# A macaron layer on eight cores: small vectors loaded as rows, local value product channel-major, orders anew

## The edit

The inverse sums become a step of their own, `B`: VectorE inverts, TensorE spreads the inverses over the 64 channels of each head by products of the broadcast inverses with the identity, and ScalarE copies the result (`inv_wide`). The value products swap their operands, so that their result is channel-major, and VectorE scales it straight into the projection's input. Small vectors (biases, norms' gains, scales of q and k) are loaded as rows; one TensorE transpose (`ROWS`) makes columns of all of them, and one product with a row of ones (`SCALES`) spreads the scales. All five orders are new; their lists of steps, left out below, hold 117 warming products before and 101 after, and 8 loads of ScalarE's function table before and 10 after.

```diff
             def scale_local(step):
 
                 _, s, ph, m = step
-                u, bank, before = PROBS_OF["N", s, ph, m], banks[BANK_OF[step]], PLAIN_BEFORE[step]
+                bank, spread = banks[BANK_OF[step]], inverses_of(step)
+                dve.wait_ge(sems["inverses_copied"], count("inverses_copied", spread))
                 dve.wait_ge(sems["heads_summed"], count("heads_summed", step))
-                if before is not None:
-                    dve.wait_ge(sems["heads_turned"], count("heads_turned", before))
-                nc.vector.reciprocal(prob_inv[:, u], prob_sum[:, u]).then_inc(sems["vector_step"], 1)
-                dve.wait_ge(sems["vector_step"], count("vector_step", step))
-                nc.vector.tensor_tensor(plain[:, PLAIN_OF[step]].rearrange("p (b d) -> p b d", d=LOCAL_D),
-                                        bank[:].rearrange("p (b d) -> p b d", d=LOCAL_D),
-                                        prob_inv[:, u].rearrange("p (b o) -> p b o", o=1).to_broadcast([P, BLOCKS, LOCAL_D]),
-                                        ALU.mult).then_inc(sems["heads_scaled"], 1)
+                nc.vector.tensor_tensor(o_t[set_of(step)][:, :, P * m:P * (m + 1)], bank[:].rearrange("p (c q) -> p c q", c=CHUNKS),
+                                        inv_wide[:, WIDE_OF[spread]], ALU.mult).then_inc(sems["heads_scaled"], 1)
...
+            def invert_sums(step):
...
+                nc.vector.reciprocal(prob_inv[:, u], prob_sum[:, u]).then_inc(sems["inverses_ready"], 1)
...
+            def copy_inverses(step):
...
+                nc.scalar.activation(inv_wide[:, WIDE_OF[step]], bank[:].rearrange("p (c q) -> p c q", c=CHUNKS),
+                                     ACT.Copy).then_inc(sems["inverses_copied"], 1)
...
+            def spread_inverses(step):
+                bank, u = bank_for(step), PROBS_OF[("N",) + step[1:]]
+                pe.wait_ge(sems["inverses_ready"], count("inverses_ready", step))
+                for c in range(CHUNKS):
+                    for odd in range(2):
+                        h, r0 = 2 * c + odd, LOCAL_D * odd
+                        last = nc.tensor.matmul(bank[r0:r0 + LOCAL_D, P * c:P * (c + 1)],
+                                                prob_inv[:, u, h:h + 1].to_broadcast([P, LOCAL_D]), ident[:],
+                                                start=True, stop=True)
+                last.then_inc(sems["inverses_spread"], 1)
...
             def values(step):
...
-                    for h in range(LOCAL_HEADS):
-                        for half in range(2):
+                    for c in range(CHUNKS):
+                        for half, odd in ((0, 0), (0, 1), (1, 0), (1, 1)):
                             of_window = (val if half else between)[a][:, m]
+                            h, r0, at = 2 * c + odd, LOCAL_D * odd, P * c + WINDOW * half
                             q0, d0 = P * h + WINDOW * half, LOCAL_D * h
-                            last = nc.tensor.matmul(bank[WINDOW * half:WINDOW * (half + 1), d0:d0 + LOCAL_D],
-                                                    turned[:, u, q0:q0 + WINDOW], of_window[:, d0:d0 + LOCAL_D],
-                                                    start=True, stop=True)
+                            last = nc.tensor.matmul(bank[r0:r0 + LOCAL_D, at:at + WINDOW], of_window[:, d0:d0 + LOCAL_D],
+                                                    turned[:, u, q0:q0 + WINDOW], start=True, stop=True)
...
                 elif group == "scales":
                     for m, name in enumerate(("L0_ffn_q_scale", "L0_ffn_k_scale")):
-                        for l in range(LAYERS):
-                            src = a[name][l:l + 1].to_broadcast([P, LOCAL_D])
-                            sp.dma_start(qk_scale[:, m, l], src).then_inc(scales_loaded, 16)
+                        sp.dma_start(scale_row[:, P * m:P * (m + 1)],
+                                     a[name].rearrange("(o l) d -> o (l d)", o=1)).then_inc(scales_loaded, 16)
...
-                elif group == "b":
-                    for l in range(LAYERS):
-                        for m in range(2 * HC):
-                            at, rows = w1_cols(m)
-                            sp.dma_start(b1[0:rows, l, m:m + 1],
-                                         a["L0_ffn_b1"][l, at:at + rows].rearrange("(p o) -> p o", o=1)).then_inc(b_loaded, 16)
...
-                    w = ("bq", "bk").index(group)
-                    sp.wait_ge(pads_cleared, 1)
-                    for j in range(P // PAD_D):
-                        src = a[f"L0_attn_{group}"][PAD_D * j:PAD_D * (j + 1)].rearrange("(c d) -> d c", d=FULL_D)
-                        for b in range(len(PARTS)):
-                            at = PAD_D * j + FULL_D * b
-                            sp.dma_start(bias_qk[at:at + FULL_D, w], src).then_inc(bias_loaded, 16)
...
+                if kind == "ROWS":
+                    pe.wait_ge(rows_loaded, 16 * N_ROWS)
+                    n = ROWS_BK + CHUNKS
+                    last = nc.tensor.transpose(bank[:, 0:n], vectors[:], ident[0:n, 0:n])
+                if kind == "SCALES":
+                    pe.wait_ge(scales_loaded, 2 * 16)
+                    pe.wait_ge(rows_cleared, 1)
+                    last = nc.tensor.matmul(bank[:, 0:T], one_row[:], scale_row[:], start=True, stop=True)
...
```

More of the change, by code:

```diff
@@ L64 @@
 PLAIN = 2
+WIDE = 2
 INVERSES = 4
@@ L78 @@
     ("table", 1)] + [(f"w1_{x}", 1) for x in ("scaled", "hi", "lo")] + [(f"wf_{x}", 0) for x in ("scaled", "hi", "lo")]
-LOADS = ("x", "x_second", "entry_q", "entry_k", "entry_v", "rope", "scales", "w1", "ln", "qkv_second", "wf", "out_first",
-         "out_second", "b", "f", "bq", "bk")
+LOADS = ("x", "x_second", "entry_q", "entry_k", "entry_v", "rope", "scales", "w1", "rows", "qkv_second", "wf", "out_first",
+         "out_second", "wof")
 ENTRY = LOADS[2:5]
@@ new lines @@
+V.0.5.0.1.0 Y.0.5.6.0.0 V.0.5.1.1.0 LNT.1.4.1.1.0 Y.0.5.8.0.0 Y.0.5.10.0.0 Y.0.5.7.0.0 QF.1.4.0.1.0 QF.1.4.2.1.0
+QF.1.4.1.1.0 QF.1.4.3.1.0 V.0.5.3.1.0 V.0.5.2.1.0 OT.0.6.0.1.0 STATE.0.6.0.1.0 SPLIT.0.6.0.0.0 Q.0.6.0.1.0
+VALF.1.4.0.1.0 VAL.0.6.0.1.0 Q.0.6.1.1.0 Q.0.6.2.1.0 Y.1.5.3.0.0 Y.1.5.0.0.0 Q.0.6.3.1.0 Y.1.5.4.0.0 Y.1.5.5.0.0
+Y.1.5.2.0.0 Y.1.5.9.0.0 Y.1.5.1.0.0 Y.1.5.11.0.0 Y.1.5.10.0.0 V.1.5.1.1.0 Y.1.5.7.0.0 Y.1.5.6.0.0 V.1.5.0.1.0
+Y.1.5.8.0.0 R.0.6.0.1.0 R.0.6.1.1.0 V.1.5.3.1.0 V.1.5.2.1.0 OT.1.6.0.1.0 X.0.7.1.1.0 R.0.6.3.1.0 R.0.6.2.1.0
@@ L215 @@
+LNT.1.10.0.1.0 W1.1.10.0.1.0 W1.1.10.1.1.0 W1.1.10.2.1.0
 """
 DVE_TEXT = """
[L217 to L220 removed]
@@ L271 @@
+XADD.1.10.0.0.0
 """
@@ L362, in sums_of, with inverses_of @@
     return ("V",) + unit[1:]
+def inverses_of(unit):
+    return ("B",) + unit[1:]
 def released(step):
@@ L376, in weights_of @@
     kind, _, ph, n = step
+    if kind == "FOLD" and part == 0:
+        return [ROWS]
     if kind in ("Q", "VAL") and part == 0:
@@ L399, in weights_of @@
         if what == "table" and m > 0:
-            return made(("table", 0))
+            return made(("table", 0)) + [SCALES]
+        if what == "table":
+            return [SCALES]
+        if what in ("w1_scaled", "wf_scaled"):
+            return [ROWS]
     return []
@@ L486 @@
 VALUES_OF, VALUES_BEFORE = turns(ACT_ORDER, lambda x, part: x[0] == "VALF", lambda x: x, VALUES_FULL)
-PLAIN_OF, PLAIN_BEFORE = {}, {}
-for slots, before in (turns(DVE_ORDER, lambda x, part: x[0] == "V" and part == 1, lambda x: x, PLAIN),
-                      turns(ACT_ORDER, lambda x, part: x[0] == "V" and part == 1, lambda x: x, PLAIN)):
-    PLAIN_OF.update(slots)
-    PLAIN_BEFORE.update(before)
+WIDE_OF, WIDE_BEFORE = turns(ACT_ORDER, lambda x, part: x[0] == "B", lambda x: x, WIDE)
+PLAIN_OF, PLAIN_BEFORE = turns(ACT_ORDER, lambda x, part: x[0] == "V" and part == 1, lambda x: x, PLAIN)
 def ahead(text, kind):
@@ L663, in macaron @@
         wof = sb("wof", [P, C])
-        lng = sb("lng", [P, LAYERS])
-        lnb = sb("lnb", [P, LAYERS])
-        b1 = sb("b1", [P, LAYERS, 2 * HC])
+        vectors = sb("vectors", [ROWS_BK + CHUNKS, P])
+        columns = sb("columns", [P, ROWS_BK + CHUNKS])
+        b1 = columns[:, 0:ROWS_B2].rearrange("p (l m) -> p l m", l=LAYERS)
+        b2, lng, lnb = [columns[:, n:n + LAYERS] for n in (ROWS_B2, ROWS_G, ROWS_LB)]
+        bias_v = columns[:, ROWS_BV:ROWS_BV + 1]
+        bias_qk = [columns[:, n:n + CHUNKS] for n in (ROWS_BQ, ROWS_BK)]
+        one_row = sb("one_row", [1, P])
+        scale_row = sb("scale_row", [1, T])
+        out_row = sb("out_row", [1, C])
         b1f = sb("b1f", [P, LAYERS, 2 * HC])
-        b2 = sb("b2", [P, LAYERS])
         bof = sb("bof", [P, C])
         neg_half = sb("neg_half", [P, LOCAL_HEADS])
-        bias_v = sb("bias_v", [P, 1])
-        bias_qk = sb("bias_qk", [P, 2, CHUNKS])
         low_rows = sb("low_rows", [P, 2])
@@ L746, in macaron @@
         wf_loaded = sem("wf_loaded")
-        bias_loaded = sem("bias_loaded")
-        b_loaded = sem("b_loaded")
```

(86 more changed lines are left out.)

314 lines of the change are left out of this document (160 added, 154 removed).

## What the kernel has to compute

```python
def _layer(x, wqkv, qs, ksc, wo, lg, lb, w1, b1, w2, b2):       # twice in each _ffn
    q, k, v = split(shift_token(x) @ wqkv)                      # 8 heads of 64
    q, k = rotary_xpos(l2norm(q) * qs, l2norm(k) * ksc)
    o = local_attention(q, k, v)     # windows of 64, each looks at itself and the one before
    x = x + o @ wo
    h = layernorm(shift_token(x)) * lg + lb
    a, g = split(h @ w1 + b1)                                   # 341 each
    return x + (a * gelu(g)) @ w2 + b2
...
x = x + 0.5 * _ffn(_layernorm(x))                               # two layers
x = x + _attn(_layernorm(x))         # full causal attention, 16 heads of 8, with bq, bk, bv, bo
x = x + 0.5 * _ffn(_layernorm(x))                               # the same two layers again
```

## Baseline

| what | value |
|---|---|
| median of 3 runs | 265.56 us (265.38 to 266.36) |
| time of the profiled execution | 266.22 us |
| span of its slowest core | 264.4 us |
| TensorE busy, of the span | 91% |
| VectorE, ScalarE, GpSimd busy | 76%, 67%, 48% |
| TensorE's share of the chain that ended last | 47% |
| VectorE's, ScalarE's share of it | 22%, 13% |
| granted TensorE clock, slowest core | 0.980 |

### Profiler output for the unedited kernel

The page is one execution under the profiler, slowest core; times in us unless marked ns, Lnnn a source line. Parts: engine busy times, 40 slices in busy tenths (PEclk is TensorE's granted clock), DMA queues, the critical chain, the costliest instruction groups (busy, mean ns, idle before and its releaser), DMA issues.

```text
span 264.4 us, 6723 instructions; the slowest of 8 cores (259.9 to 264.4 us)
## 1 busy us (share of the span) xinstructions
PE 240.8 (91%) x2475; PEld 175.2 (66%) x2475; DVE 201.2 (76%) x446; ACT 177.7 (67%) x527; POOL 127.3 (48%) x153
## 2 busy tenths in 40 slices
PE   6679899999999999998999999699999889999984
PEld 2446677877667777766545656378879566777862
DVE  6899996579999636799666549889754899975452
ACT  2449999937799794532924495569984459998520
POOL 2789998817999035103000109878210489951010
PEclk9999999999999999999959999979999999999999
DMA  5755240000201100000000000010200010110001
GB/s 125 150 130 130 60 139 4 0 2 0 62 21 24 43 0 2 0 4 0 0 2 2 1 2 0 11 31 24 62 0 2 1 39 4 42 43 0 2 0 40
DMA packets 10684, 7.98 MB, mean 30 GB/s; under 512 B 4722, under 2 KB 8348, under 8 KB 10652
## 3 DMA queue, kind: packets, MB, share of 16 engines
q1 hardware_dynamic: 10652, 7.55, 12.3%
HBM read 4.14 MB, written 0.26 MB: 17 GB/s over the span
## 4 chain that ended last, share of the span: by engine, by line
PE 47%; DVE 22%; ACT 13%; issue 10%; POOL 5%; DMA 2%; POOLq 0%; SPq 0%; ACTq 0%; DVEq 0%
PE bank L1487 9%; PE bank L1624 5%; ACT probs L1096 4%; PE bank L1664 4%; PE bank L1552 4%; DVE parts L1394 4%; PE bank L1576 4%; PE bank L1714 3%; PE bank L1595 3%; DVE h_lo L1383 3%; PE bank L1695 3%; POOL sums L962 2%; DVE sums L1402 2%; PE bank L1534 2%; ACT squares L1163 2%
## 5 line engine op out<-in xcount | busy, mean ns | idle before, releaser
L962 POOL TENSOR_TENSOR sums<-sums,neg_half 128x8 f32<-128x8 f32 x32 | 54.2, 1694 | 2.7
L954 POOL TENSOR_TENSOR rstd<-rstd,neg_half 128x2 f32<-128x2 f32 x14 | 10.2, 729 | 92.1 <-DVE rstd L1343 91.9
L1096 ACT ACTIVATE probs<-bank,neg_max 128x128 f32<-128x128 f32 x128 | 45.6, 400 | 1.0 <-DVE neg_max L1279 0.8
L1394 DVE TENSOR_TENSOR parts<-bank,rope 128x1024 f32<-128x1024 f32 x32 | 38.6, 1215 | 2.0 <-ACT squares L1163 1.9
L1720 PE MATMUL unread<-zeros 128*128 128x512 bf16 x117 | 37.0, 401 | 2.0 <-POOL ident L943 2.0
L1096 ACT ACTIVATION_READ_ACCUMULATOR probs<-bank,neg_max 128x1 f32 x128 | 30.6, 239 | 0.0
L1487 PE MATMUL bank<-wqkv_hi,h_hi 128*128 128x512 f32 x48 | 22.0, 459 | 7.4 <-DVE h_lo L1383 6.0
L1163 ACT ACTIVATE squares<-bank 128x512 f32<-128x512 f32 x32 | 19.0, 608 | 13.4 <-PE bank L1487 13.2
L1279 DVE TENSOR_REDUCE neg_max<-bank 128x4 f32<-128x512 f32 x32 | 21.2, 685 | 5.6 <-PE bank L1552 5.4
L1402 DVE TENSOR_REDUCE sums<-squares 128x8 f32<-128x512 f32 x32 | 21.4, 678 | 2.0 <-ACT squares L1163 1.9
L1576 PE MATMUL bank<-ident,probs 128*128 128x128 f32 x128 | 19.3, 278 | 1.8 <-ACT probs L1096 1.1
(11 more groups left out here) (159 smaller groups left out, 614.0 us busy)
## 6 DMA issues: line engine op xcount, KB each, us to landing
between<-val SPq DMA_DIRECT2D x24, 128.0 KB, 2.3
raw_qkv<-in_L_ffn_wqkv_dram SPq DMA_DIRECT2D x3, 256.0 KB, 4.4
raw_qkv<-in_L_ffn_wqkv_dram SPq DMA_DIRECT2D x1, 768.0 KB, 6.1
raw_w<-in_L_ffn_w_dram SPq DMA_DIRECT2D x2, 341.0 KB, 3.8
wo<-in_L_ffn_wo_dram SPq DMA_DIRECT2D x2, 256.0 KB
x_sb<-in_L_attn_x_dram SPq DMA_DIRECT2D x2, 128.0 KB, 3.3
rope<-in_rope_dram SPq DMA_DIRECT2D x1, 256.0 KB, 4.7
w<-in_L_ffn_w_dram SPq DMA_DIRECT2D x2, 128.0 KB
```

The lines of the kernel that those rows point to most:

```text
L962: nc.gpsimd.tensor_tensor(sums[:, u], sums[:, u], neg_half[:], ALU.pow).then_inc(sems["norms_ready"], 1)
L1096: last = nc.scalar.activation(probs[:, u, row], bank[:, P * n:P * (n + 1)], ACT.Exp, bias=neg_max[:, u, row:row + 1], accum_out=prob_sum[: ...
L1394: nc.vector.tensor_tensor(parts[:, u].rearrange("p o (h d) -> p o h d", d=LOCAL_D), bank[:].rearrange("p (o h d) -> p o h d", o=1, d=LOCAL ...
```

## On the chip

Slower: a run takes 2.0% more time than it did.

| what | before | after |
|---|---|---|
| median of the timed runs | 265.47 us (264.21 to 266.36) | 270.65 us (270.19 to 271.38) |
| ratio, with its 95% interval | 1 | 1.0201 [1.0154, 1.0249] |
| time of the profiled execution | 266.22 us | 270.19 us |
| span of its slowest core | 264.4 us | 268.4 us |
| TensorE busy, one core each whose records are complete | 238.0 us in 261.3 | 246.2 us in 267.7 |

What follows compares the result with a forecast made beforehand. The prediction took TensorE to bound the kernel, busy for 91% of the span. Its sum was 265.6 + 1.6 (TensorE's load) - 4.6 (shorter edges) - 1.5 (loads by rows) = 261.1 us; it predicted 261.0 us, range 256.0 to 267.0.

Steps and rivals of the forecast that it cites:

- TensorE bounds the kernel: Whole span: TensorE is busy for 91% of it and leads the chain that ended last with 47%.
- Spreading costs 6.7 us more than the transposes: Local value path: per unit, spreading about 1.08 us for transposes of 0.66 us; 0.42 us more in each of 16 units.
- The fear that they would not (1.8 us a unit): Local value path: spread products don't overlap in pairs, take 1.8 us and stay on the path; chance of slower 0.14.
- Its 269 us: Whole kernel, strongest way to the other side: 11 us more of TensorE work against the gains gives about 269 us.
- the gains as counted: Output projection edges and entry: 4.6 us from the shorter way, 1.5 us from loads by rows.
- 16 warming products fewer return 5.1 us: New orders: 101 warming products in place of 117, priced at 37.0 us for 117, return 5.1 us.
- TensorE's load grows by 1.6 us: TensorE, whole span: 6.7 us more for spreading less 5.1 us of warming products, about 1.6 us.
- The way from scaling to output projection is 1.35 us shorter at eight edges: Four local phases, two streams: projection starts 0.15 us after scaling, 1.35 us earlier; under half counted, 4.6 us.
- the 10.8 us that the prediction had for them: Scaling to output projection: what all eight edges would give if all were bare, 10.8 us.
- Loads by rows gain 1.5 us at the entry: Entry: loads by rows clear the queue, where one bias load issues for 5.97 us; 1.5 us counted.

## Review

### Why the prediction was wrong

The prediction was 261.0 us, 1.7% faster; the kernel took 270.65 us, 2.0% slower. **The main cause is the new value path: it costs more TensorE work than it removes, and what it shortens doesn't pay.** Set alone into the kernel before, with its loads and its orders, it made the kernel 4.0% slower (275.64 us, 10.5 us by the ratio). On cores that were granted the full clock (0.998 and more) it cost 7.3 us (260.9 to 268.2 us), as much as it added to the spread over the transposes (17.40 us for 10.04). With the inverse sums spread in bf16, which cuts the spread products from 17.40 to 6.57 us and leaves everything else, the loss was 1.2% (3.2 us), and 0.5 us at the full clock.

By the steps of the prediction:

- **"TensorE bounds the kernel."** It bore out for work that is added: 7.4 us more for spreading than for transposes went with 7.3 us more time at the full clock. It is not a rule for work taken away again in every order: with all of the change in place, the same bf16 spread took 11.0 us off TensorE and 0.9% (2.4 us) off the time. With TensorE at 235.2 us, under the 238.0 of before, the kernel was still 1.1% slower.
- **Spreading costs 6.7 us more than the transposes.** Right: 17.50 us for 10.04, 7.5 us more. The products did overlap in pairs, as the prediction took from the value products: 16 records in 1.02 to 1.09 us. The fear that they would not (1.8 us a unit) didn't come true, so the kernel came out slow by another way than that one. Its 269 us don't follow from its own terms either: 16 times 1.8 - 0.66 is 18.2 us, less 5.1 for the warming products 13.1, and less the gains as counted 272.6 us. The Trainium skill, "TensorEngine Tiling (Array Packing)", Key Properties, says that tiles of the array work independently, so loads and products of different tiles can run in parallel; the trace agrees, as in the kernel before value products for the two halves start in pairs 0.01 us apart (at 37.68 and 37.69 us on core 3) and last 0.27 us each.
- **16 warming products fewer return 5.1 us, so TensorE's load grows by 1.6 us.** This is a step that failed. They returned 1.9 us (36.61 to 34.72), since those that were left ran longer: 0.34 us in the mean in place of 0.31. The prediction took the mean of a group whose members last from 0.24 to 0.53 us, and the slow ones, which stand at the entry, stayed slow for longer on most cores after the change. It left out the change's own small products (scales, rows and bias, 1.9 us), which ate the rest. TensorE's load grew by 8.1 us and not 1.6. Beyond that, warming products fill waits; fewer of them are not time gained where the wait stays.
- **The way from scaling to output projection is 1.35 us shorter at eight edges, 4.6 us of it counted.** At the last edge it became exactly as short as said, 0.15 us for 1.50, and all eight together shrank from 16.3 to 5.0 us, by more than the 10.8 us that the prediction had for them. The gain from it is the other step that failed. With the value path alone and the spread in bf16, cheaper than the old transposes, the eight edges took 1.7 us at the full clock, and the kernel was 0.5 us slower there and not 4.6 faster. The edges were not bare: in the kernel before, TensorE sat idle ahead of all eight projections for 0.6 us together, since it worked for the other stream meanwhile. What came in is a wait of VectorE's scaling for a copy of the inverses that passes VectorE, TensorE and ScalarE, 6.8 us in 5 waits; but a core that had all of it spanned 260.7 us, beside 259.9 to 261.3 us before, so it can be only a small part of the loss.
- **The clock, which the prediction put at nothing.** The time is that of the slowest core. With the value path in the orders of before, in fp32 and in bf16, that core was granted 0.974 to 0.981 in all eight runs, in those of the kernel before beside them 0.987 to 0.993. The 3.2 us of the bf16 kernel are 0.5 to 2.0 us at a like clock, and the rest goes with the lower one. Whether the value path brings the lower clock or something else does was not tried, and what the 0.5 to 2.0 us are stays open: the banks of the accumulator memory, which are now held in another order, are one possible reason. In the kernel after the clock explains none of the loss, as its slowest cores had 0.990 to 0.994; its two more loads of ScalarE's table were not tried by themselves.
- **Loads by rows gain 1.5 us at the entry.** Wrong in sign. The loads did shrink: the load of one bias, which had issued for 5.97 us, took 0.96. But alone they made the kernel 0.3% (0.9 us) slower. The queue wasn't what TensorE waited for at the entry. The scales now cost TensorE a fp32 product of one partition (0.69 to 1.22 us) among the warming products. On four of the eight cores these then kept taking 0.46 us each where they took 0.24 before, and the first projection started 1.0 us later with the loads by rows alone and 1.7 us later in the kernel after (medians of the 8 cores: 11.35 and 12.0 for 10.3).

That the orders are new was in the prediction only as fewer warming products. In the time measured they give something back. Value path and loads alone add up to 4.0% + 0.3%, and the kernel after is at 2.0%, so the orders give back about 2.3% (6 us) if the parts simply add. A second way, the whole change in the old orders less a fault at the entry, where TensorE waited 7.1 us for the scales (5.64%, less the 2.79% - 0.33% that this place of the scales had cost beside the loads), stands at 3.2%, so that the orders give back 1.2%, 3 us. The two differ by where the new steps were set into the old orders, so 3 to 6 us is what can be said. Much of it may be the clock: at 0.998 and more the parts are 7.3 and 0.4 us and the kernel after stands 6.7 us above before (267.55 us, 6 cores), which leaves 1 us for the orders. With the bf16 spread they give back 0.4% (1.2% + 0.3% for 1.1%). The new orders with the old value path set in by hand were at 4.8%, which doesn't say what the orders are worth by themselves.

The steps that failed are enough for the outcome: with 8.1 us of TensorE work for 1.6, no gain from the edges and none from the loads, the prediction's sum gives 273.7 us, beside 270.65 measured. The 3 us between them are no more than the orders may have given back.

### What to carry to other kernels

When a step of full TensorE is traded for another, price both in TensorE's own busy time, and give a shortened edge no credit until something shows that it is what the next step waits for; here eight edges that shrank by 11 to 15 us together, and ahead of which TensorE had idled 0.6 us, gained nothing that could be measured. Products with the identity that only move numbers are worth trying in bf16 where the precision allows it: the data type set most of the price of this change. Don't take a group's mean for those of its members that a change removes, nor read a value path and the orders made for it apart: run each part alone. And where the slowest core sets the time, compare cores at a like granted clock before a small difference is put down to a mechanism.

### What the runs showed of the hardware that was not expected

- **fp32 against bf16 for the same products.** 128 spread products left 256 records and 17.40 to 17.50 us in fp32, 128 records and 6.57 us in bf16: 2.7 times less. A fp32 transpose, in contrast, is one record, and 64 of 128x128 took 10.04 us. The Trainium skill, "FP8 and Floating Point Precision", TensorE Precision Notes, counts four passes through the array for true fp32; the trace shows two records a product and a factor of 2.7 for this shape, where pairs overlap, so the measured ratio is used here.
- **A product of one partition isn't small.** A row of ones by a row of 256 scales, fp32, took 1.22 us as two records at the entry, among warming products of 0.45 us each, as much as a whole unit's spread; on a core whose next warming products took 0.30 it took 0.69 us.
- **The warming products' own time changed without a sign in the granted clock.** Before, the first fourteen took 0.34 us each in the mean on core 3 and the six behind them 0.24; on the same core of the kernel after those before 8.6 us took 0.45 to 0.46, and with rows alone those up to 11.5 us did, while the granted clock stood at 1.00, the 2.4 GHz level, in both. It differs from core to core of one run: with rows alone, the six were at 0.24 us on four of the eight cores. What held them wasn't isolated.
- **Cores with the same program are granted different clocks, and it shows in the time.** The value path with the bf16 spread spanned 260.7 us on a core at 1.000 and 266.8 us on one at 0.974, in one run.
